# Splitting every matmul of a GRU block into four column groups of 32

## The chip, the cores and the metric

The kernel runs on one core of one Trainium2 chip. The metric is device time in microseconds of that core, from start to end of one execution. TensorE does the matrix products, VectorE (DVE) and ScalarE (ACT) the elementwise work, GpSimd (POOL) fills, copies and indirect transfers; the queue of SyncE (SP) issues the plain DMAs.

## What is computed

Two layers, each a recurrence over time followed by a mixture of experts, on x of shape (4, 256, 128). All is fp32. The first recurrence is a GRU over 256 steps and sets most of the time:

```python
def step(H, xs):
    xz, xr, xh = xs                       # input products, known ahead
    Z = sigmoid(xz + H @ Whz.T + bhz)
    R = sigmoid(xr + H @ Whr.T + bhr)
    H_tilda = tanh(xh + R * H @ Whh.T + bhh)
    H_new = Z * H + (1.0 - Z) * H_tilda
    Y = H_new @ Whq.T + bhq
    return (H_new, Y)
# layer 0: x = x + moe(Y), 8 experts of width 512, top 2, capacity 269 rows
# layer 1: causal conv, a diagonal linear recurrence, projection,
#          then 7 experts of width 352 (top 1) and one shared expert
```

## The kernel before

The state is kept transposed, features on the 128 partitions, so a step's product with a 128x128 weight matrix moves only four columns (the batch of 4). The 256 steps are eight blocks of 32 (`gru_block`). Block 0 is written out; blocks 1 to 7 are a hardware loop (`Fori(1, BLOCKS)`) on each engine.

The program has no scheduler: each engine's order is the order of the code, and the engines meet at counting semaphores. A step on TensorE is: the r gate's two products with `Q4` and `P2` (the state is written as a sum of these two, so that the half that is ready early can be multiplied early), one side matmul, the z gate's product with `G`, a filler `keep_warm(WARM_A)`, the candidate's product with `RH4`, a second side matmul, a filler `keep_warm(WARM_B)`. The side matmuls (`up`, `down`) are the layer's experts applied to the block before, 128 columns each, two per step. The fillers are bf16 products of a constant with 480 columns into a bank that nobody reads. In block 0 the side matmuls are fillers of 512 columns and, every fourth step, the input products of a later block (`x_products`), which ScalarE moves to the SBUF tile `xp`.

On ScalarE a step is tanh for r (`tr`), one gelu of the side work, tanh for z (`tz`), tanh for the candidate (`ht`). On VectorE it is `RH4` from `tr`, `Q4` from `tz`, the first half of the side work (`side(i, t, 0)`: every fourth step a 128x128 update of an expert sum), `P2` from `tz` and `ht`, the new state `G` from `Q4` and `P2`, and the second half of the side work. `RH4` is what the candidate's product waits for; `P2` is what the next step's r product waits for.

At a block's turn the input products of the next block are put into the three gate banks by a product with the identity: `inject(2, i)` at step 0, `inject(0, i + 1)` and `inject(1, i + 1)` at step 31. They read `xp` at a column offset that depends on the loop counter. After the loop the last block's experts run with the same `up` and `down`, interleaved with products and transposes of the next stage.

Each fp32 matmul of the code is two load/multiply pairs in the trace (LDWEIGHTS under PEld, MATMUL under PE), each bf16 one is one pair. The wait for a semaphore stands on the first load.

Of the kernel before, what the change touches and what calls it, by code (L numbers as in the profile page):

```python
# [53 lines left out]
HEAD = 192  # L54
GRP = 512
MPG = GRP // P

def adaln_ffn_kernel(nc, a, out):
    with ExitStack() as ctx:  # L60
        def sb(name, shape, dt=F32):
            return ctx.enter_context(nc.sbuf_tensor(name, shape, dt))
# [4 lines left out]
        def sem(name):  # L67
            return ctx.enter_context(nc.semaphore(name))
# [7 lines left out]
        ident = small[:, 11:11 + P]  # L76
        x_sb = small[:, 11 + P:]
        gw = sb("gw", [P, 7, P])
# [12 lines left out]
        wr_q, wr_p, wz_g, wh_rh, wq_g = (gws[:, k, :] for k in range(5))  # L91
        gb = sb("gb", [P, 3])
        xp = sb("xp", [P, 3, (BLOCKS + 1) * P])
        G = sb("G", [P, B, STEPS])
        Q4 = sb("Q4", [P, B])
        P2 = sb("P2", [P, B])
# [121 lines left out]
        xp_ps, xp_done = sem("xp_ps"), sem("xp_done")  # L218
# [74 lines left out]
        @block.gpsimd  # L293
        def _(pool):
            nc.gpsimd.memset(warm[:, :], 1.0).then_inc(warm_set, 1)  # L295
            nc.gpsimd.memset(xp[:, :, BLOCKS * P:], 0.0)
            nc.gpsimd.memset(x1p[:, :, 0:KCONV - 1], 0.0)
            nc.gpsimd.memset(hT[0][:, :, :], 0.0)
            nc.gpsimd.memset(hT[1][:, :, :], 0.0).then_inc(gelu_done, 1)
            nc.gpsimd.memset(oh_cur[0][:, :], 0.0)  # L300
            nc.gpsimd.memset(oh_cur[1][:, :], 0.0)
            nc.gpsimd.memset(A_cur[0][:, :], 0.0)
            nc.gpsimd.memset(A_cur[1][:, :], 0.0).then_inc(down_ps, 1)
            nc.gpsimd.memset(prob[:, :, :], -1.0)
            nc.gpsimd.memset(ones8[:, :], 1.0)
            nc.gpsimd.memset(vb[:, :, :, I1:], 0.0)
            nc.gpsimd.memset(zeros, 0.0)
            nc.gpsimd.memset(pref[:, 0:2, :], 0.0).then_inc(pool_set, 1)

            pool.wait_ge(keep_done, 7)  # L310
            for k in range(BLOCKS - 1):
                for c in range(2):
                    o = A[c][:, k + 1, :]
                    nc.gpsimd.tensor_scalar(o, o, kg[c][:, k:k + 1], None, ALU.mult).then_inc(mix, 1)  # L314
                pool.wait_ge(mix, 3 * k + 2)
                nc.gpsimd.tensor_tensor(A[0][:, k + 1, :], A[0][:, k + 1, :], A[1][:, k + 1, :], ALU.add).then_inc(mix, 1)

            pool.wait_ge(xc_stored, 16)
            pool.wait_ge(rows_known, 1)
            for j in range(SORTED):  # L320
                nc.gpsimd.indirect_dma_start(out=xs[:, j, :], out_offset=None, in_=xc_dram,  # L321
                                             in_offset=bass.IndirectOffsetOnAxis(source[:, j:j + 1], 0))\
                    .then_inc(xs_loaded[j], 16)

            pool.wait_ge(rows_known, 2)
            pool.wait_ge(stored, 48)
            for j in range(SORTED):
                pool.wait_ge(ys_done, j + 1)
                nc.gpsimd.indirect_dma_start(out=out, compute_op=ALU.add, out_offset=bass.IndirectOffsetOnAxis(target[:, j:j + 1], 0),  # L329
                                             in_=ys[:, j, :], in_offset=None).then_inc(returned, 16)  # L330

        @block.tensor
        def _(pe):
            def mm(o, lhsT, rhs, start=False, stop=False):
                return nc.tensor.matmul(o, lhsT, rhs, start=start, stop=stop, skip_group_check=True)  # L335

            def transpose(o, x, start=True):
                return nc.tensor.matmul(o, x, ident, start=start, stop=True, is_transpose=True, skip_group_check=True)  # L338

            def keep_warm(n):  # L340

                mm(ps_warm[:, 0:n], warm[:, 0:P], warm[:, 0:n], start=True, stop=True)

            def x_products(i):

                pe.wait_ge(in_x, 16)
                if i >= 2:
                    pe.wait_ge(xp_done, i - 1)
                for g in range(3):
                    last = mm(ps_misc[:, g * P:(g + 1) * P], gw[:, g, :], x_sb[:, i * P:(i + 1) * P],  # L350
                              start=(g == 0), stop=True)
                last.then_inc(xp_ps, 1)

            def inject(g, i):

                return mm(bank[g][:, 0:P], ident, xp[:, g, bass.ds(i * P, P)], start=True)

            def inject_first(g):

                mm(bank[g][:, 0:P], gw[:, g, :], x_sb[:, 0:P], start=True)  # L360
                mm(bank[g][:, 0:P], ident, gb[:, g:g + 1].to_broadcast([P, P]))

            def y_product(i):
                pe.wait_ge(g_rdy, i * STEPS + 1)
                mm(ps_misc[:, 0:P], wq_g, G[:, :, :].rearrange("p b t -> p (b t)"), start=True, stop=True)\
                    .then_inc(yt_ps, 1)

            def router_product(s):
                pe.wait_ge(yt_done, s)
                mm(ps_misc[:, 0:E0], yT[:, :], wg[:, :], start=True, stop=True).then_inc(lg_ps, 1)  # L370

            def up(s, e, c):
                if c == 0:
                    pe.wait_ge(gelu_done, gelu_cnt(s, e - 2))
                    if e == 0:
                        pe.wait_ge(yt_done, s)
                m = mm(ps_h[e % 2][:, c, :], w1[:, e, c * P:(c + 1) * P], yT[:, :], start=(c == 0), stop=True)
                if c == HC - 1:
                    m.then_inc(up_ps, 1)

            def down(s, e, c, o=ps_y, behind=1):
                if c == 0:
                    pe.wait_ge(gelu_done, gelu_cnt(s, e))
                    pe.wait_ge(acc_done, down_cnt(s, e - behind))
                m = mm(o, hT[e % 2][:, c, :], w2[:, e, c, :], start=(c == 0), stop=(c == HC - 1))
                if c == HC - 1:
                    m.then_inc(down_ps, 1)

# [16 lines left out]
            def gru_block(i, side):  # L405
                for t in range(STEPS):
                    n = i * STEPS + t
                    pe.wait_ge(q_rdy, n + 1)
                    mm(pre[0][:, :, t], wr_q, Q4[:, :])
                    pe.wait_ge(p_rdy, n + 1)  # L410
                    mm(pre[0][:, :, t], wr_p, P2[:, :]).then_inc(r_pre, 1)

                    if t == 0:

                        inject_first(2) if side is first_side else inject(2, i)
                    else:
                        side(i, t, 0)
                    pe.wait_ge(g_rdy, n + 1)
                    mm(pre[1][:, :, t], wz_g, G[:, :, (t - 1) % STEPS]).then_inc(z_pre, 1)  # L420
                    if t == 0 and side is not first_side:
                        y_product(i)
                    elif t == STEPS - 1:
                        pe.wait_ge(r_act, n + 1)
                        inject(0, i + 1)
                    else:
                        keep_warm(WARM_A)
                    pe.wait_ge(rh_rdy, n + 1)
                    mm(pre[2][:, :, t], wh_rh, RH4[:, :], stop=True).then_inc(h_pre, 1)
                    if t == 0:  # L430
                        side(i, 0, 0)
                    side(i, t, 1)
                    if t == STEPS - 1:
                        pe.wait_ge(z_act, n + 1)
                        inject(1, i + 1)
                    elif t not in (0, 1):
                        keep_warm(WARM_B)

# [352 lines left out]
        def _(dve):  # L791
# [93 lines left out]
            def gru_block(i, side):  # L885
                for t in range(STEPS):
# [2 lines left out]
                    dve.wait_ge(r_act, n + 1)  # L889
                    dve.wait_ge(g_rdy, n + 1)  # L890
                    V.scalar_tensor_tensor(out=RH4[:, :], in0=tr[:, :], scalar=1.0, in1=Gp, op0=ALU.add, op1=ALU.mult).then_inc(rh_rdy, 1)  # L891
                    dve.wait_ge(z_act, n + 1)
                    V.scalar_tensor_tensor(out=Q4[:, :], in0=tz[:, :], scalar=1.0, in1=Gp, op0=ALU.add, op1=ALU.mult).then_inc(q_rdy, 1)  # L893
                    side(i, t, 0)
                    dve.wait_ge(h_act, n + 1)
                    V.scalar_tensor_tensor(out=P2[:, :], in0=tz[:, :], scalar=-1.0, in1=ht[:, :], op0=ALU.add, op1=ALU.mult).then_inc(p_rdy, 1)  # L896
                    dve.wait_ge(p_rdy, n + 2)
# [301 lines left out]
```

## Time and profile before

| | us |
|---|---|
| median of 3 runs (lowest, highest) | 555.74 (555.59, 556.80) |
| span of the profiled execution | 554.8 |
| TensorE busy, multiplies / loads | 538.5 (97%) / 485.8 (88%) |
| VectorE / ScalarE / GpSimd busy | 272.2 / 238.2 / 51.3 |
| mean granted TensorE clock, as a share of full speed | 0.99 |

The profiled execution has no time of its own but its span, which is 0.9 us below the median of the runs. In the profile every matmul bears line L335, the helper `mm`, so groups are told apart by the tiles they read: `Q,gws`, `P,gws`, `G,gws` and `RH,gws` are the four recurrent products, `yT,w` and `w,hT` the side matmuls, `warm` the fillers. A busy TensorE row means that some multiply is in flight, not that the array is full.

### The profile page before, as it was taken

How to read it: one execution, taken by the hardware profiler on the slowest of the kernel's cores; microseconds unless marked ns; L12 is line 12 of the kernel's file. 1: busy time of each engine (PE TensorE's matmuls, PEld its weight loads, DVE VectorE, ACT ScalarE, POOL GpSimd, SP SyncE). 2: the span in 40 equal slices, each digit the busy share in tenths (PEclk: the TensorE clock that was granted, in tenths of full speed). 3: DMA queues.
4: the chain of work that ended last, by engine and by line, in shares of the span. 5: the costliest groups of instructions: out<-in, count | busy, mean ns of one | idle time of the engine just before them, and what ended most of it. 6: DMA issues, size and time to landing. Idle time of an engine off the chain costs nothing.

```text
span 554.8 us, 12875 instructions
## 1 busy us (share of the span) xinstructions
PE 538.5 (97%) x4236; PEld 485.8 (88%) x4246; DVE 272.2 (49%) x1468; ACT 238.2 (43%) x1124; POOL 51.3 (9%) x67
## 2 busy tenths in 40 slices
PE   9999999999999999999999999999999999998991
PEld 6777899999999999999999999999999998656991
DVE  2333355445544554455445544554455456857451
ACT  2333344444444444444444444444444445442550
POOL 3000000000000000000000000000000007002786
PEclk9999999999999999999999999999999999989997
DMA  8950000000000000000000000000000000001443
GB/s 317 339 194 1 0 2 2 2 1 0 0 0 0 0 0 0 0 0 0 0 0 0 0 0 0 0 0 0 0 0 0 0 0 2 1 25 45 74 38 33
DMA packets 9783, 14.93 MB, mean 27 GB/s; under 512 B 2304, under 2 KB 8576, under 8 KB 9120
## 3 DMA queue, kind: packets, MB, share of 16 engines
q1 hardware_dynamic: 7296, 12.80, 6.6%
q0 software_dynamic: 2464, 1.84, 3.0%
q8 instruction: 12, 0.20, 0.2%
q14 instruction: 11, 0.09, 0.1%
HBM read 11.75 MB, written 2.89 MB: 26 GB/s over the span
## 4 chain that ended last, share of the span: by engine, by line
PE 92%; POOL 3%; DVE 2%; issue 1%; ACT 1%; DMA 1%; POOLq 0%; DVEq 0%
PE bank L335 91%; POOL out L329 2%; PE bank L338 1%; DMA xs<-xc_rows,source 1%; DVE conv L964 1%; POOLq L60 0%; ACT xc L750 0%; POOL xs L321 0%; DVE A L864 0%; DVE conv L961 0%; DVE Yg L1011 0%; DVE U L1001 0%; DVE S L1005 0%; DVE Bg L998 0%; ACT Bt L736 0%
## 5 line engine op out<-in xcount | busy, mean ns | idle before, releaser
L335 PE MATMUL bank<-warm 128*128 128x480 bf16 (+1 forms) x558 | 197.8, 370 | 1.6 <-POOL warm L295 1.3
L704 ACT ACTIVATE tr<-bank 128x4 f32<-128x4 f32 x256 | 44.3, 173 | 187.8 <-PE bank L335 187.8
L335 PE MATMUL bank<-w,hT 128*128 128x128 f32 x528 | 113.8, 309 | 0.0
L335 PE MATMUL bank<-yT,w 128*128 128x128 f32 x512 | 113.6, 312 | 0.0
L335 PEld LDWEIGHTS bank<-Q,gws 128*128 128x128 f32 x512 | 95.1, 190 | 10.8 <-DVE Q L893 3.6
L335 PEld LDWEIGHTS bank<-RH,gws 128*128 128x128 f32 x512 | 76.3, 188 | 23.0 <-DVE RH L891 5.3
L674 ACT ACTIVATE hT<-bank,b 128x128 f32<-128x128 f32 x260 | 91.5, 364 | 10.6 <-PE bank L335 10.6
L891 DVE SCALAR_TENSOR_TENSOR RH<-tr,G 128x4 f32<-128x4 f32 x256 | 42.4, 165 | 105.6 <-ACT tr L704 105.5
L335 PE MATMUL bank<-P,gws 128*128 128x4 f32 x512 | 93.8, 254 | 0.0
L335 PE MATMUL bank<-RH,gws 128*128 128x4 f32 x512 | 87.6, 241 | 0.0
L335 PEld LDWEIGHTS bank<-warm 128*128 128x128 bf16 x568 | 79.7, 144 | 6.3 <-issue 3.0
L335 PEld LDWEIGHTS bank<-G,gws 128*128 128x128 f32 x528 | 81.8, 191 | 1.2 <-DVE G L900 0.3
L893 DVE SCALAR_TENSOR_TENSOR Q<-tz,G 128x4 f32<-128x4 f32 x256 | 42.4, 166 | 72.7 <-ACT tz L707 72.7
L335 PEld LDWEIGHTS bank<-P,gws 128*128 128x128 f32 x512 | 77.8, 192 | 0.0
L335 PEld LDWEIGHTS bank<-w,hT 128*128 128x128 f32 x528 | 77.2, 192 | 0.2
L335 PEld LDWEIGHTS bank<-yT,w 128*128 128x128 f32 x512 | 75.7, 192 | 0.7 <-issue 0.2
L335 PE MATMUL bank<-G,gws 128*128 128x4 f32 (+1 forms) x528 | 75.2, 215 | 0.6
L335 PE MATMUL bank<-Q,gws 128*128 128x4 f32 x512 | 73.6, 214 | 0.1
L709 ACT ACTIVATE ht<-bank 128x4 f32<-128x4 f32 x256 | 44.5, 174 | 60.2 <-PE bank L335 60.2
L896 DVE SCALAR_TENSOR_TENSOR P<-tz,ht 128x4 f32<-128x4 f32 x256 | 41.7, 163 | 47.7 <-ACT ht L709 47.2
L314 POOL TENSOR_SCALAR A<-A,kg 128x128 f32<-128x128 f32 x14 | 8.5, 619 | 455.2 <-DVE kg L941 455.2
L707 ACT ACTIVATE tz<-bank 128x4 f32<-128x4 f32 x256 | 44.4, 174 | 7.4 <-PE bank L335 4.7
(179 smaller groups left out, 422.7 us busy)
## 6 DMA issues: line engine op xcount, KB each, us to landing
v<-in_v SPq DMA_DIRECT2D x3, 1536.0 KB, 12.5
w<-in_w SPq DMA_DIRECT2D x2, 2048.0 KB, 11.7
out<-ys SPq DMA_DIRECT2D x1, 896.0 KB, 16.1
xc_rows<-xct SPq DMA_DIRECT2D x1, 516.0 KB, 4.4
out<-acc SPq DMA_DIRECT2D x2, 256.0 KB, 2.5
gw<-in_gw SPq DMA_DIRECT2D x1, 448.0 KB, 3.0
small<-in_small SPq DMA_DIRECT2D x1, 448.0 KB, 6.0
b<-in_b SPq DMA_DIRECT2D x1, 256.0 KB, 14.1
```

What stands on the lines that cost most here:

```text
L314: nc.gpsimd.tensor_scalar(o, o, kg[c][:, k:k + 1], None, ALU.mult).then_inc(mix, 1)
L329: nc.gpsimd.indirect_dma_start(out=out, compute_op=ALU.add, out_offset=bass.IndirectOffsetOnAxis(target[:, j:j + 1], 0), in_=ys[:, j, :], ...
L335: return nc.tensor.matmul(o, lhsT, rhs, start=start, stop=stop, skip_group_check=True)
L338: return nc.tensor.matmul(o, x, ident, start=start, stop=True, is_transpose=True, skip_group_check=True)
L674: g = nc.scalar.activation(hT[e % 2][:, c, :], ps_h[e % 2][:, c, :], ACT.Gelu_apprx_tanh, bias=b1[:, e, c:c + 1])
L704: nc.scalar.activation(tr[:, :], pre[0][:, :, t], ACT.Tanh, scale=0.5).then_inc(r_act, 1)
L707: nc.scalar.activation(tz[:, :], pre[1][:, :, t], ACT.Tanh, scale=0.5).then_inc(z_act, 1)
L709: nc.scalar.activation(ht[:, :], pre[2][:, :, t], ACT.Tanh).then_inc(h_act, 1)
L891: V.scalar_tensor_tensor(out=RH4[:, :], in0=tr[:, :], scalar=1.0, in1=Gp, op0=ALU.add, op1=ALU.mult).then_inc(rh_rdy, 1)
L893: V.scalar_tensor_tensor(out=Q4[:, :], in0=tz[:, :], scalar=1.0, in1=Gp, op0=ALU.add, op1=ALU.mult).then_inc(q_rdy, 1)
L896: V.scalar_tensor_tensor(out=P2[:, :], in0=tz[:, :], scalar=-1.0, in1=ht[:, :], op0=ALU.add, op1=ALU.mult).then_inc(p_rdy, 1)
L964: o = V.scalar_tensor_tensor(out=dst, in0=src, scalar=h0[:, k:k + 1], in1=dst, op0=ALU.mult, op1=ALU.add)
```

## The change

A helper `tiled` replaces `mm` in everything that the blocks issue. It issues one product as four: 32 columns of the stationary operand (32 output features) at a time, into PSUM partitions 0 to 31, 32 to 63, 64 to 95 and 96 to 127. The moving operand is the same for all four. A wait still stands on the first instruction alone and the semaphore is raised by the last. The fillers, side matmuls, injections, y and router products are all issued so; the last block's `up` and `down` too, since they share the functions. The matmuls of the stages behind stay as they are.

The injections no longer read `xp` at a computed offset. GpSimd copies the next block's 3x128 columns to a fixed tile `xp_next` once a block, after the block's first candidate product, and TensorE waits for the copy (`xp_moved`) at step 31.

On VectorE the first half of the side work moves from behind `Q4` to ahead of it.

```diff
+COLS = 32
+        xp_next = sb("xp_next", [P, 3, P])
...
+            for i in range(BLOCKS):
+                if i + 1 < BLOCKS:
+                    pool.wait_ge(xp_done, i + 1)
+                pool.wait_ge(h_pre, i * STEPS + 1)
+                nc.gpsimd.tensor_copy(xp_next[:, :, :], xp[:, :, (i + 1) * P:(i + 2) * P]).then_inc(xp_moved, 1)
...
+            def tiled(o, lhsT, rhs, start=False, stop=False):
+
+                for c in range(0, P, COLS):
+                    last = mm(o[c:c + COLS], lhsT[:, c:c + COLS], rhs, start, stop)
+                return last
...
-                mm(ps_warm[:, 0:n], warm[:, 0:P], warm[:, 0:n], start=True, stop=True)
+                tiled(ps_warm[:, 0:n], warm[:, 0:P], warm[:, 0:n], start=True, stop=True)
...
-            def inject(g, i):
-
-                return mm(bank[g][:, 0:P], ident, xp[:, g, bass.ds(i * P, P)], start=True)
+            def inject(g):
+
+                return tiled(bank[g][:, 0:P], ident, xp_next[:, g, :], start=True)
...
-                m = mm(ps_h[e % 2][:, c, :], w1[:, e, c * P:(c + 1) * P], yT[:, :], start=(c == 0), stop=True)
+                m = tiled(ps_h[e % 2][:, c, :], w1[:, e, c * P:(c + 1) * P], yT[:, :], start=(c == 0), stop=True)
...
-                    mm(pre[0][:, :, t], wr_p, P2[:, :]).then_inc(r_pre, 1)
+                    tiled(pre[0][:, :, t], wr_p, P2[:, :]).then_inc(r_pre, 1)
...
                     elif t == STEPS - 1:
                         pe.wait_ge(r_act, n + 1)
-                        inject(0, i + 1)
+                        pe.wait_ge(xp_moved, i + 1)
+                        inject(0)
...
                     V.scalar_tensor_tensor(out=RH4[:, :], in0=tr[:, :], scalar=1.0, in1=Gp, op0=ALU.add, op1=ALU.mult).then_inc(rh_rdy, 1)
+                    side(i, t, 0)
                     dve.wait_ge(z_act, n + 1)
                     V.scalar_tensor_tensor(out=Q4[:, :], in0=tz[:, :], scalar=1.0, in1=Gp, op0=ALU.add, op1=ALU.mult).then_inc(q_rdy, 1)
-                    side(i, t, 0)
```

How it stands on TensorE, first before, in a step of the looped blocks (`bank0` to `bank2` are the gates r, z and candidate, `bank3` the side work, `bank7` the filler's):

```order
L335 MATMUL bank0<-Q4,gws 128x4 [waits q_rdy]
L335 MATMUL bank0<-P2,gws 128x4 [waits p_rdy]
L335 MATMUL bank3<-yT,w1 128x128
L335 MATMUL bank1<-G,gws 128x4 [waits g_rdy]
L335 MATMUL bank7<-warm 128x480
L335 MATMUL bank2<-RH4,gws 128x4 [waits rh_rdy]
```

Then the change, on the same engine in a step of block 0, where the side matmul is a filler of 512 columns:

```order
L343 MATMUL bank0<-Q4,gws 32x4 [waits q_rdy]
L343 MATMUL bank0<-Q4,gws 32x4 x3
L343 MATMUL bank0<-P2,gws 32x4 [waits p_rdy]
L343 MATMUL bank0<-P2,gws 32x4 x3
L343 MATMUL bank7<-warm 32x512 x4
L343 MATMUL bank1<-G,gws 32x4 [waits g_rdy]
L343 MATMUL bank1<-G,gws 32x4 x3
L343 MATMUL bank7<-warm 32x480 x4
L343 MATMUL bank2<-RH4,gws 32x4 [waits rh_rdy]
L343 MATMUL bank2<-RH4,gws 32x4 x3
```

No product has changed its place; each has become four with 32 output features, the first with the wait.

On VectorE, a step with an update of an expert sum, before:

```order
L891 SCALAR_TENSOR_TENSOR RH4<-tr,G 128x4 [waits g_rdy,r_act]
L893 SCALAR_TENSOR_TENSOR Q4<-tz,G 128x4 [waits z_act]
L864 SCALAR_TENSOR_TENSOR A_cur0<-bank5,oh_cur0,A_cur0 128x128 [waits down_ps]
L896 SCALAR_TENSOR_TENSOR P2<-tz,ht 128x4 [waits h_act]
L897 REGISTER_ALU
```

and the change, same place:

```order
L906 SCALAR_TENSOR_TENSOR RH4<-tr,G 128x4 [waits g_rdy,r_act]
L879 SCALAR_TENSOR_TENSOR A_cur0<-bank5,oh_cur0,A_cur0 128x128 [waits down_ps]
L909 SCALAR_TENSOR_TENSOR Q4<-tz,G 128x4 [waits z_act]
L911 SCALAR_TENSOR_TENSOR P2<-tz,ht 128x4 [waits h_act]
L912 REGISTER_ALU
```

The update has moved past `Q4`; `P2` keeps its place behind both.

## Rows read from the trace of the kernel before

**Rows 1.** The page: share of the span that each engine is busy.
```profile
PE 538.5 (97%) x4236; PEld 485.8 (88%) x4246; DVE 272.2 (49%) x1468; ACT 238.2 (43%) x1124; POOL 51.3 (9%) x67
```
**Rows 2.** Busy time by stretch: us, busy (instructions) by engine, clock, DMA share, GB/s.
```profile
7.00:65.00 58.00, 57.30 (x407) 45.71 (x416) 19.49 (x122) 19.91 (x114) 0.00 (x0) 1.00 0.50 177
65.00:453.00 388.00, 388.00 (x3182) 365.34 (x3181) 191.97 (x1131) 176.05 (x906) 0.00 (x0) 1.00 0.00 0
453.00:475.00 22.00, 21.89 (x173) 19.74 (x172) 15.52 (x62) 11.17 (x39) 11.58 (x21) 1.00 0.01 1
```
**Rows 3.** Timeline of one looped step: start us, us, engine, line, what, idle before.
```profile
301.00 0.30 PEld L335 LDWEIGHTS bank<-RH,gws 128*128 128x128 f32 x2
301.05 0.34 PE L335 MATMUL bank<-RH,gws 128*128 128x4 f32 x2
301.22 0.30 PEld L335 LDWEIGHTS bank<-yT,w 128*128 128x128 f32 x2
...
301.42 0.17 ACT L709 ACTIVATE ht<-bank 128x4 f32<-128x4 f32 x1 [0.23 <-PE bank L335]
...
301.55 0.37 PE L335 MATMUL bank<-warm 128*128 128x480 bf16 x1
...
301.63 0.16 DVE L896 SCALAR_TENSOR_TENSOR P<-tz,ht 128x4 f32<-128x4 f32 x1 [0.23 <-ACT ht L709]
301.75 0.28 PE L335 MATMUL bank<-Q,gws 128*128 128x4 f32 x2
...
301.87 0.30 PEld L335 LDWEIGHTS bank<-P,gws 128*128 128x128 f32 x2
301.89 0.36 PE L335 MATMUL bank<-P,gws 128*128 128x4 f32 x2
...
302.29 0.17 ACT L704 ACTIVATE tr<-bank 128x4 f32<-128x4 f32 x1 [0.70 <-PE bank L335]
...
302.50 0.17 DVE L891 SCALAR_TENSOR_TENSOR RH<-tr,G 128x4 f32<-128x4 f32 x1 [0.21 <-ACT tr L704]
302.56 0.36 PE L335 MATMUL bank<-warm 128*128 128x480 bf16 x1
302.72 0.19 PEld L335 LDWEIGHTS bank<-RH,gws 128*128 128x128 f32 x1
```
**Rows 4.** Line L335's instructions: duration ns min/median/max.
```profile
L335 PE MATMUL bank<-Q,gws x512: 167/252/354, 6.7 to 451.8; 128*128 128x4 f32 x171
L335 PE MATMUL bank<-yT,w x512: 275/275/377, 70.8 to 471.8; 128*128 128x128 f32 x171
```
**Rows 5.** Timeline of nine small bf16 products behind a long one.
```profile
498.05 0.19 PE L335 MATMUL bank<-chosen,earlier_bf 128*128 128x64 bf16 x1
498.05 0.28 PEld L335 LDWEIGHTS bank<-chosen,warm 128*128 128x128 bf16 x8 [0.33 <-issue]
498.08 0.35 PE L335 MATMUL bank<-chosen,warm 128*128 128x64 bf16 x8
```
**Rows 6.** Instruction groups by shape: count, busy us, mean ns, idle before.
```profile
L335 PE MATMUL bank<-w,hT 128*128 128x128 f32 x528 | 113.8, 309 | 0.0
L335 PE MATMUL bank<-yT,w 128*128 128x128 f32 x512 | 113.6, 312 | 0.0
L335 PEld LDWEIGHTS bank<-chosen,warm 128*128 128x128 bf16 x8 | 0.3, 96 | 0.3 <-issue 0.3
```
**Rows 7.** Timeline of VectorE in a step with an update, and the step before it.
```profile
304.22 0.17 DVE L891 SCALAR_TENSOR_TENSOR RH<-tr,G 128x4 f32<-128x4 f32 x1 [0.21 <-ACT tr L704]
...
305.06 0.16 DVE L896 SCALAR_TENSOR_TENSOR P<-tz,ht 128x4 f32<-128x4 f32 x1 [0.24 <-ACT ht L709]
...
305.93 0.17 DVE L891 SCALAR_TENSOR_TENSOR RH<-tr,G 128x4 f32<-128x4 f32 x1 [0.30 <-ACT tr L704]
306.38 0.17 DVE L893 SCALAR_TENSOR_TENSOR Q<-tz,G 128x4 f32<-128x4 f32 x1 [0.28 <-ACT tz L707]
306.46 0.34 DVE L862 TENSOR_SCALAR A_cur<-bank,oh_cur 128x128 f32<-128x128 f32 x1
306.78 0.16 DVE L896 SCALAR_TENSOR_TENSOR P<-tz,ht 128x4 f32<-128x4 f32 x1
```
**Rows 8.** The page: the two instruction queues, one DMA issue's landing time, last.
```profile
q8 instruction: 12, 0.20, 0.2%
q14 instruction: 11, 0.09, 0.1%
...
out<-acc SPq DMA_DIRECT2D x2, 256.0 KB, 2.5
```
**Rows 9.** GpSimd's 128x128 multiplies after the loop: duration ns min/median/max.
```profile
L314 POOL TENSOR_SCALAR A<-A,kg x14: 592/602/774, 460.0 to 471.0; 128x128 f32<-128x128 f32 x14
```
**Rows 10.** Timeline of block 0: a step that waits for data.
```profile
21.00 0.17 DVE L891 SCALAR_TENSOR_TENSOR RH<-tr,G 128x4 f32<-128x4 f32 x1 [0.48 <-ACT tr L704]
21.22 0.30 PEld L335 LDWEIGHTS bank<-RH,gws 128*128 128x128 f32 x2 [0.18 <-DVE RH L891]
```

More of the change, by code:

```diff
@@ L217, in adaln_ffn_kernel @@
         weights_scaled, gbias_sum = sem("weights_scaled"), sem("gbias_sum")
-        xp_ps, xp_done = sem("xp_ps"), sem("xp_done")
+        xp_ps, xp_done, xp_moved = sem("xp_ps"), sem("xp_done"), sem("xp_moved")
         r_pre, z_pre, h_pre = sem("r_pre"), sem("z_pre"), sem("h_pre")
@@ L349, in x_products @@
                 for g in range(3):
-                    last = mm(ps_misc[:, g * P:(g + 1) * P], gw[:, g, :], x_sb[:, i * P:(i + 1) * P],
+                    last = tiled(ps_misc[:, g * P:(g + 1) * P], gw[:, g, :], x_sb[:, i * P:(i + 1) * P],
                               start=(g == 0), stop=True)
                 last.then_inc(xp_ps, 1)
-            def inject(g, i):
-                return mm(bank[g][:, 0:P], ident, xp[:, g, bass.ds(i * P, P)], start=True)
+            def inject(g):
+                return tiled(bank[g][:, 0:P], ident, xp_next[:, g, :], start=True)
             def inject_first(g):
-                mm(bank[g][:, 0:P], gw[:, g, :], x_sb[:, 0:P], start=True)
-                mm(bank[g][:, 0:P], ident, gb[:, g:g + 1].to_broadcast([P, P]))
+                tiled(bank[g][:, 0:P], gw[:, g, :], x_sb[:, 0:P], start=True)
+                tiled(bank[g][:, 0:P], ident, gb[:, g:g + 1].to_broadcast([P, P]))
             def y_product(i):
                 pe.wait_ge(g_rdy, i * STEPS + 1)
-                mm(ps_misc[:, 0:P], wq_g, G[:, :, :].rearrange("p b t -> p (b t)"), start=True, stop=True)\
+                tiled(ps_misc[:, 0:P], wq_g, G[:, :, :].rearrange("p b t -> p (b t)"), start=True, stop=True)\
                     .then_inc(yt_ps, 1)
@@ L369, in router_product @@
                 pe.wait_ge(yt_done, s)
-                mm(ps_misc[:, 0:E0], yT[:, :], wg[:, :], start=True, stop=True).then_inc(lg_ps, 1)
+                tiled(ps_misc[:, 0:E0], yT[:, :], wg[:, :], start=True, stop=True).then_inc(lg_ps, 1)
             def up(s, e, c):
@@ L384, in down @@
                     pe.wait_ge(acc_done, down_cnt(s, e - behind))
-                m = mm(o, hT[e % 2][:, c, :], w2[:, e, c, :], start=(c == 0), stop=(c == HC - 1))
+                m = tiled(o, hT[e % 2][:, c, :], w2[:, e, c, :], start=(c == 0), stop=(c == HC - 1))
                 if c == HC - 1:
@@ L408, in gru_block @@
                     pe.wait_ge(q_rdy, n + 1)
-                    mm(pre[0][:, :, t], wr_q, Q4[:, :])
+                    tiled(pre[0][:, :, t], wr_q, Q4[:, :])
                     pe.wait_ge(p_rdy, n + 1)
-                    mm(pre[0][:, :, t], wr_p, P2[:, :]).then_inc(r_pre, 1)
+                    tiled(pre[0][:, :, t], wr_p, P2[:, :]).then_inc(r_pre, 1)
                     if t == 0:
-                        inject_first(2) if side is first_side else inject(2, i)
+                        inject_first(2) if side is first_side else inject(2)
                     else:
@@ L419, in gru_block @@
                     pe.wait_ge(g_rdy, n + 1)
-                    mm(pre[1][:, :, t], wz_g, G[:, :, (t - 1) % STEPS]).then_inc(z_pre, 1)
+                    tiled(pre[1][:, :, t], wz_g, G[:, :, (t - 1) % STEPS]).then_inc(z_pre, 1)
                     if t == 0 and side is not first_side:
@@ L428, in gru_block @@
                     pe.wait_ge(rh_rdy, n + 1)
-                    mm(pre[2][:, :, t], wh_rh, RH4[:, :], stop=True).then_inc(h_pre, 1)
+                    tiled(pre[2][:, :, t], wh_rh, RH4[:, :], stop=True).then_inc(h_pre, 1)
                     if t == 0:
@@ L434, in gru_block @@
                         pe.wait_ge(z_act, n + 1)
-                        inject(1, i + 1)
+                        inject(1)
                     elif t not in (0, 1):
```

## The prediction

> **What bounds the kernel now.** I read the busy shares first. TensorE multiplies for 97% of the span [rows 1], which says little: in the looped blocks it is busy for 388.00 of 388.00 us, because fillers close every hole [rows 2]. These 388 us are 224 steps (7 blocks of 32), 1.73 us each, 70% of the time; block 0 takes another 58 us, the rest of the program about 100. So the question is what sets one step, and for that only the timeline of one step helps [rows 3]. It can be read in two ways, and both come to 1.72 us.
>
> As a queue of TensorE: two loads of one fp32 product take 0.30 us, one alone 0.19, so the second starts 0.11 behind the first. The 12 fp32 pairs of a step follow each other at 0.11 us; a filler holds the array 0.20 us (from 301.55 to the Q product at 301.75). 12 x 0.11 + 2 x 0.20 = 1.72.
>
> As a chain of data, from one RH load to the next: RH product 0.39 (301.00 to 301.39), hand-off 0.03, tanh 0.17, 0.04, P on VectorE 0.16, 0.08, P product 0.38 (301.87 to 302.25), 0.04, tanh 0.17, 0.04, RH on VectorE 0.17, 0.05. Sum 1.72. The only place in it where TensorE's queue shows is the 0.08 ahead of the P load; the hand-off to the RH load is 0.05, so the queue is worth 0.03 and the chain alone would be 1.69. Both have to get shorter for a step to get shorter. The 0.39 of a product in the chain is two loads of 0.11 and a multiply of 0.17, the shortest there is where the weights are in place [rows 4].
>
> **The change, part by part.** *Four column groups.* A step's 14 load/multiply pairs become 56. The trace of before has no product in a column group, so this is bounded. If a load is priced by its columns, 32 cost 0.11 / 4 = 0.03 us. If the four groups then work side by side, one group is through with an fp32 product in 0.03 + 0.03 + 0.17 = 0.23 us; the last group starts later by the issue of 12 instructions. The small bf16 products stand nearest: eight loads take 0.28 us, one 96 ns, so a pair comes every 26 ns [rows 5, 6], 13 ns an instruction, and 12 make 0.16. But there each load begins together with the multiply before it, so the 26 ns may be the load's own time and not the issue's. The issue therefore costs 0 to 0.16, and the product 0.23 to 0.39. Neither end is nearer to a row, and I take the middle, 0.08, which gives 0.31: 0.08 less than now, twice in the chain.
>
> In the queue, the side matmul moves 128 columns per pair and still needs 0.11 for each of its pairs, but for all groups at once; the fillers 0.20; the other eight pairs 0.03 each. 4 x 0.11 + 8 x 0.03 + 2 x 0.20 = 1.08 us, far below the chain, so the 0.03 of queue goes as well. What is late next is the chain itself: the step becomes 1.72 - 2 x 0.08 - 0.03 = 1.53 us. Savings: 224 x 0.19 = 43 us in the loop (0.03 to 0.33 a step with the bounds: 7 to 74). In block 0 the RH load waits for data with the load unit idle (0.18 us) [rows 10], so it is chain-bound too: 31 x 0.16 = 5 us (0 to 9).
>
> *VectorE's order.* Before, P follows RH by 0.85 us in a step with the update and by 0.84 in the step before it, so the update (0.34 us) ends just as `ht` comes [rows 7]: worth nothing today. With `ht` 0.08 earlier it would hold P back in 56 steps, some 4 us (56 x 0.08), which the move avoids. Ahead of Q it sits in the 0.28 us that VectorE waits for `tz` anyway; Q comes some 0.06 later and is wanted only when P is. Price 0.
>
> *The copy on GpSimd.* 3x128 columns, against 602 ns for 128: about 1.8 us, once a block [rows 9]. GpSimd does nothing in the loop [rows 2]. It waits for a product of step 0 and is waited for at step 31, some 50 us later: hidden. A stall would show only if it took over 45 us. It removes TensorE's address arithmetic for the injections, a few instructions a block: 0.
>
> *Program size.* A looped block is (3182 + 3181) / 7 = 909 loads and multiplies [rows 2] and becomes some 3640. In the loop the DMA engines move nothing [rows 2], and all instruction fetches of the program are 0.29 MB [rows 8], so the loop's code is fetched once and kept. Whether four times as much is kept, no row shows. If not, each of the six jumps back waits for a transfer; 2.5 us is the shortest landing in the page [rows 8], so 0 to 15 us; I take 10, nearer to the upper end, because four times the code is much. The Trainium skill, in "Runtime: NRT & Kernel Launch", section "Instruction fetch mechanics", gives TensorE room for 2048 instructions, refilled in order, and says that a jump to code not present stalls: by it the kept loop agrees with the trace, and the new loop would not fit, so that the term would not be 0.
>
> *After the loop.* `up` and `down` of the last block run in column groups between plain products. If going from one kind to the other lets the array run empty, that is one multiply latency, 0.17 us [rows 4], at some 16 places: 0 to 3 us; I take 2.
>
> Sum: 554.8 - 43 - 5 + 10 + 2 = 518.8 us of span; the runs' median lies 0.9 above the span, so 519.7, **520 us**.
>
> **The rivals.** *A: multiplies start in program order, loads run ahead.* Group 0's second pass of a side matmul must wait for its first pass's 0.11 us stream, and group 1's first pass stands behind it. A side matmul then costs 4 x 0.11 = 0.44 instead of 0.22, while a recurrent product falls to 4 x 0.03 = 0.13 (0.03 per group: the second load). The queue: 4 x 0.13 + 2 x 0.44 + 2 x 0.21 = 1.82, +0.10 a step, 22 us. Side matmuls outside: 528 + 512 pairs are 520 products [rows 6], 448 of them in the loop, 72 after it; with four injections and y products a block that is 100 more x 0.22 = 22 us. With the 12 us above, less 2 in block 0: 610 us. It decides where a side matmul costs more than 0.37. For it: in every row TensorE's starts are in order. Against: there is no other group in these rows that could overtake. The Trainium skill, "TensorE: Matmul & The Clock Gate", part 3 under "What overlaps and what doesn't", has multiplies as a strict FIFO in start and end, but loads pulled ahead; by it this rival would be the result.
>
> *B: nothing overlaps between groups, or the issue of 112 instructions a step is the bound.* Each pair takes its 0.03 and each side pair 0.03 + 0.11: 4 x 0.24 + 2 x 0.44 + 2 x 0.23 = 2.30 with the side loads hidden, +0.58 x 224 = 130; with 22 + 12 + 2: about 720 us. An issue of 17 to 20 ns an instruction ends at 1.9 to 2.3 us a step, 600 to 720. Against it stand the 13 ns of the small products, but they were a burst of 16 [rows 5].
>
> *C: the groups do overlap, but the issue eats it* (0.16, its upper bound): 555.7 - 7 + 12 = about 560, or 555 if the code is kept.
>
> **How the numbers follow.** The forecast 0.54, A 0.22, B 0.18, C 0.06. The forecast's own range is 485 to 550: 0.27 to 0.04 a step with its terms. The whole range has to take in A, so it is 485 to 625, and leaves out B and the forecast's best corner. Faster by over 0.2% (about what a measurement of this kernel can tell from no change) 0.54, within 0.2% 0.03, slower 0.43.
>
> **What would show it.** Right: the timeline of a looped step has starts of the four groups within some 0.1 us, RH load to `ht` falls from 0.42 to some 0.34, the loads' busy share falls, and the step is 1.5 us. VectorE and ScalarE wait less for TensorE. 
## The result and the profile after

| | us |
|---|---|
| changed kernel, median of 4 runs (lowest, highest) | 573.38 (572.23, 575.27) |
| kernel before, beside it, median of 4 runs | 555.66 (555.50, 556.80) |
| ratio, 95% interval | 1.032 (1.030 to 1.034) |
| span of the profiled execution | 573.4 (before 554.8) |

The medians in this document take in every execution; the ratios leave out three that took over 1.5% longer than the fastest of their run: one of ten of run 2 (740.3 us), one of four of run 4 (540.1 us) and one of five of run 10 (543.8 us).

The kernel became slower by 3.2%, where 520 us and "faster" had been forecast. The profile page of the changed kernel says where to look in three of its lines: the busy shares, the granted clock in 40 slices, and the instruction queues. They answer to [rows 1] and [rows 8].

```profile
PE 492.7 (86%) x15541; PEld 361.2 (63%) x15541; DVE 274.1 (48%) x1468; ACT 225.0 (39%) x1124; POOL 55.7 (10%) x75
...
PEclk9899999989998899989998999799979999989997
...
q8 instruction: 133, 2.18, 1.6%
q14 instruction: 11, 0.09, 0.1%
```

TensorE issues 3.7 times as many loads and multiplies and is busy for 46 us less: each product is shorter. But it is now idle in 14% of the span, the clock falls at even distances, and the queue that brings TensorE its code moves 2.18 MB instead of 0.20.

The waits of TensorE's load unit, summed (who waited for whom: us in total, times, longest us), first in the kernel before, then in the changed one:

```profile
PEld bank L335 <- issue: 12.7, 45, 1.1
PEld bank L335 <- DVE RH L891: 5.3, 30, 0.2
```

```profile
PEld bank L343 <- issue: 89.3, 152, 4.0
PEld bank L343 <- DVE RH L906: 43.1, 156, 0.3
```

Two things are new. The load unit waits 43 us for `RH`, as it should if TensorE's queue has become short and the chain of data sets the step. And it waits 89 us for "issue", which is for nothing that the profile shows.

Both stand side by side in the timeline of the changed kernel (start us, us, engine, line, what, idle before). First a step that nothing disturbs, from one load of the RH product to the next:

```profile
254.96 0.16 PEld L343 LDWEIGHTS bank<-RH,gws 128*32 128x32 f32 x8 [0.25 <-DVE RH L906]
254.96 0.24 PE L343 MATMUL bank<-RH,gws 128*32 128x4 f32 x8
...
255.05 0.41 PE L343 MATMUL bank<-yT,w 128*32 128x128 f32 x8
...
255.12 0.15 DVE L909 SCALAR_TENSOR_TENSOR Q<-tz,G 128x4 f32<-128x4 f32 x1
...
255.27 0.17 ACT L724 ACTIVATE ht<-bank 128x4 f32<-128x4 f32 x1 [0.23 <-PE bank L343]
...
255.48 0.16 DVE L911 SCALAR_TENSOR_TENSOR P<-tz,ht 128x4 f32<-128x4 f32 x1 [0.21 <-ACT ht L724]
...
255.70 0.16 PEld L343 LDWEIGHTS bank<-P,gws 128*32 128x32 f32 x8
...
256.01 0.17 ACT L719 ACTIVATE tr<-bank 128x4 f32<-128x4 f32 x1 [0.56 <-PE bank L343]
...
256.21 0.17 DVE L906 SCALAR_TENSOR_TENSOR RH<-tr,G 128x4 f32<-128x4 f32 x1
...
256.43 0.16 PEld L343 LDWEIGHTS bank<-RH,gws 128*32 128x32 f32 x8 [0.28 <-DVE RH L906]
```

From 254.96 to 256.43 is 1.47 us, where it was 1.72 [rows 3]. The eight loads of a product take 0.16 us together and one takes 0.11, so all eight begin within 0.05. From the first load to the tanh that reads the product it is 0.31 us in both products of the chain, where it was 0.42: 2 x 0.11, and the 0.03 of queue ahead of P, make the 0.25. The load unit now waits for `RH` in every such step.

Then the step before it, and the end of the block that follows:

```profile
253.06 0.17 DVE L915 SCALAR_TENSOR_TENSOR G<-Q,P 128x4 f32<-128x4 f32 x1
254.16 0.16 PEld L343 LDWEIGHTS bank<-Q,gws 128*32 128x32 f32 x8 [1.50 <-issue]
...
300.69 0.21 PEld L343 LDWEIGHTS bank<-Q,gws 128*32 128x32 f32 x8 [3.65 <-issue]
```

The row at 253.06 is the last that VectorE has to do for the step; it ends at 253.23, and TensorE starts Q, whose operand was there before that, only at 254.16. At the six jumps back the load unit stands still for 3.64 to 4.01 us. From 253 us to the end of this block there are 13 places where TensorE neither loads nor multiplies for over 0.05 us. Twelve of them, 0.06 to 1.1 us long, stand 252 to 254 loads and multiplies apart, which with the few register instructions between is some 256 instructions.

What comes after a hole at a jump is seen in the busy times by stretch (us, busy (instructions) of PE, PEld, DVE, ACT, POOL, clock, DMA share, GB/s), for the 6.8 us behind the one at 297 us and the rest of that block:

```profile
299.00:305.80 6.80, 5.11 (x160) 4.68 (x164) 2.18 (x11) 2.03 (x10) 0.51 (x1) 0.50 0.02 5
305.80:355.00 49.20, 44.32 (x1655) 31.77 (x1651) 25.00 (x149) 21.01 (x119) 0.00 (x0) 1.00 0.02 4
```

```profile
q8 instruction: 17, 0.28, 2.0%
```

where before it moved nothing [rows 2]. So the hypothesis for the runs: the looped block, 3679 TensorE instructions instead of 961, is fetched anew each time. I call it theory F. Its rivals: the irregular steps and the clock are the column groups' own doing (G), or the fetches cost only at the jump (F2, against a rate that TensorE outruns, F1).

### The profile page after: what moved, and what is told of

It is laid out like the page before. It is cut to its first block, busy times and chain, and to the rows that moved or that the text cites. A ratio compares the mean times of both kernels' runs of the same rounds, so it can differ in the third digit from the quotient of the medians.

```text
span 573.4 us, 35477 instructions
## 1 busy us (share of the span) xinstructions
PE 492.7 (86%) x15541; PEld 361.2 (63%) x15541; DVE 274.1 (48%) x1468; ACT 225.0 (39%) x1124; POOL 55.7 (10%) x75
## 3 DMA queue, kind: packets, MB, share of 16 engines
q8 instruction: 133, 2.18, 1.6%
## 4 chain that ended last, share of the span: by engine, by line
PE 79%; issue 12%; POOL 3%; DVE 2%; ACT 2%; DMA 1%; POOLq 0%; DVEq 0%
PE bank L343 78%; POOL out L337 3%; PE bank L352 1%; ACT xp L677 1%; DMA xs<-xc_rows,source 1%; DVE conv L979 1%; POOLq L61 0%; ACT xc L765 0%; POOL xs L329 0%; DVE conv L976 0%; DVE P L911 0%; DVE Q L909 0%; ACT tr L719 0%; DVE Yg L1026 0%; DVE x1p L966 0%
## 5 line engine op out<-in xcount | busy, mean ns | idle before, releaser
L343 PE MATMUL bank<-warm 128*32 128x480 bf16 (+1 forms) x2203 | 219.0, 381 | 4.7 <-issue 3.4
L343 PE MATMUL bank<-yT,w 128*32 128x128 f32 x2048 | 106.3, 281 | 5.2 <-issue 4.9
L343 PE MATMUL bank<-w,hT 128*32 128x128 f32 x2112 | 107.4, 288 | 0.2 <-issue 0.2
L343 PEld LDWEIGHTS bank<-Q,gws 128*32 128x32 f32 x2048 | 64.2, 113 | 61.7 <-issue 34.7
L343 PE MATMUL bank<-Q,gws 128*32 128x4 f32 x2048 | 62.9, 175 | 30.8 <-issue 29.8
L343 PEld LDWEIGHTS bank<-G,gws 128*32 128x32 f32 x2112 | 71.1, 115 | 14.0 <-issue 11.7
L343 PEld LDWEIGHTS bank<-warm 128*32 128x32 bf16 x2203 | 71.2, 100 | 10.5 <-issue 6.9
L343 PE MATMUL bank<-G,gws 128*32 128x4 f32 (+1 forms) x2112 | 68.5, 179 | 10.4 <-issue 9.8
L343 PE MATMUL bank<-P,gws 128*32 128x4 f32 x2048 | 67.7, 182 | 7.5 <-issue 5.5
L343 PE MATMUL bank<-RH,gws 128*32 128x4 f32 x2048 | 68.1, 182 | 6.4 <-issue 6.1
```

## The experiments

All times are medians beside runs of the kernel before on the same chip (555.2 to 556.0 us). The last column is the time from the first `tr` to the last, 255 steps, from the row of the 256 activations in each trace; the rest of the span takes 109 to 112 us in all of them. The counts of instructions are within one of what the traces hold between two jumps (962 before, 3678 in the change). The trace of run 10 is of the execution that took 543.8 us, so its last column does not go with its median.

| run | TensorE instructions in the looped block | median us | ratio to before (95%) | 255 steps, us |
|---|---|---|---|---|
| before | 961 | 555.7 | | 444.7 |
| the change | 3679 | 573.4 | 1.032 (1.030 to 1.034) | 463.5 |
| 1 groups of 64 | 1867 | 549.2 | 0.987 (0.982 to 0.991) | 438.8 |
| 2 one group of 128 | 961 | 556.7 | 1.002 (1.001 to 1.003) | 445.7 |
| 3 change, no loop | written out | 541.7 | 0.976 (0.973 to 0.979) | 428.1 |
| 4 change, quarter fillers | 3325 | 537.2 | 0.962 (0.954 to 0.970) | 424.7 |
| 5 groups of 64, no loop | written out | 504.0 | 0.907 (0.905 to 0.909) | 393.0 |
| 6 quarter fillers, no loop | written out | 506.1 | 0.909 (0.905 to 0.912) | 394.9 |
| 7 before, fillers in ten pieces | 2025 | 1021.5 | 1.838 (1.834 to 1.841) | 911.1 |
| 8 as 5, old order on VectorE | written out | 503.5 | 0.906 (0.904 to 0.907) | 393.2 |
| 9 before, no loop | written out | 554.9 | 0.998 (0.997 to 0.999) | 443.9 |
| 10 groups of 64, half fillers | 1749 | 510.9 | 0.915 (0.909 to 0.921) | 432.6 (of 543.8) |
| 11 as 10, no loop | written out | 504.1 | 0.906 (0.905 to 0.908) | 393.2 |
| 12 mixed, no loop | written out | 795.9 (one execution) | | 681.9 |

**1. Half as many groups.**

```diff
-COLS = 32
+COLS = 64
```

> The change with groups of 64 columns instead of 32, two to a product. Theory F (code fetching): the changed kernel's undisturbed step is 1.47 us, and what it loses, it loses waiting for instructions, since its looped block of some 3680 TensorE instructions is fetched anew each time. With two groups the looped block has 1867. If that is kept like the 961 of before, the instruction queue moves nothing in the loop, the steps are all alike, at 0.28 to 0.30 us a product in the chain (two loads of 0.055 and 0.17) 1.50 to 1.57 us, and the total is 505 to 520 us. If it is just too long to be kept, one hole of 3 to 4 us at each of six jumps and about 535 us. Rival G (the groups themselves are irregular, or the lower granted clock is their doing): steps of 1.5 to 2.5 us remain and the time is at or above that of before, 555 us.

549.2 us, neither the 505 to 520 nor quite the 535. Undisturbed steps are 1.51 us and come in unbroken rows, so there is nothing irregular in column groups as such. The loop is not kept: in one block the instruction queue moves

```profile
q8 instruction: 9, 0.15, 1.1%
```

and the only holes stand at the jumps, as here in the timeline:

```profile
220.79 0.30 PEld L343 LDWEIGHTS bank<-Q,gws 128*64 128x64 f32 x4 [3.09 <-issue]
```

What it has over my 535 is the clock. The 223 steps between the first and the last `tr` of the looped blocks take 48 us more than 223 x 1.513. The six steps with a jump have 21 of these, the other steps in which the granted clock is 0.50 have 27, and all the rest 0.2. Over the 340 us of most of the loop the mean clock is 0.89:

```profile
60.00:400.00 340.00, 321.40 (x5508) 273.62 (x5505) 165.49 (x977) 139.87 (x784) 3.55 (x7) 0.89 0.01 3
```

**2. One group.**

```diff
-COLS = 32
+COLS = 128
```

> The change with one group of 128 columns: all of it but the splitting (the copy by GpSimd, the fixed tile, the order on VectorE). Both theories: the splitting alone moves the time, so this is the kernel before within 0.3%, 554 to 557 us, step 1.72 us. If the copy or the order cost something of their own, it shows here as more than 557.

556.7 us, ratio 1.002. All of the change but the splitting costs about a microsecond.

**3. The loop written out.**

```diff
-            with pe.Fori(1, BLOCKS) as i:
+            for i in range(1, BLOCKS):
                 gru_block(i, side)
```

> The change with TensorE's loop over blocks 1 to 7 written out, so that nothing is jumped back to; ScalarE and VectorE keep their loops. Theory F1 (each fetch of 256 instructions takes about 3.6 us and the next begins only then, so TensorE can't be fed faster than that): the 3.4 us holes at the block ends and the falls of the clock behind them go, the holes at every 256 instructions stay; a block as the first looped one without its last hole, about 52 us, total 530 to 545 us. Theory F2 (only the jump is dear, the holes inside a block are its after-effect): all steps 1.47 us, 224 x 1.47 = 330 us, total 490 to 505 us. Rival G: no change, 573 us.

541.7 us, inside F1's range and far from F2's 505. The jumps' holes and the clock's falls in the loop are gone; TensorE still waits 57 us for issue:

```profile
PEld bank L343 <- issue: 56.6, 120, 2.7
PEld bank L343 <- DVE RH L906: 56.2, 209, 0.4
```

```profile
70.80:434.00 363.20, 337.53 (x12614) 241.15 (x12610) 190.00 (x1123) 155.42 (x899) 3.55 (x7) 1.00 0.02 4
```

The 223 steps between the first and the last `tr` of blocks 1 to 7 take 363.5 us, 52.2 for a block of 32, and a block is 3679 / 256 = 14.4 fetches: 3.6 us a fetch, 14 ns an instruction. That is the rate at which TensorE gets its code; the packets of the instruction queue bear it out, 3.7 us apart in the median. The undisturbed step wants 115 instructions in 1.47 us, 3.3 us for 256. The shortfall is the 35 us between 363.5 and 223 x 1.474 = 328.7.

**4. A quarter of each filler.**

```diff
-                tiled(ps_warm[:, 0:n], warm[:, 0:P], warm[:, 0:n], start=True, stop=True)
+                mm(ps_warm[0:COLS, 0:n], warm[:, 0:COLS], warm[:, 0:n], start=True, stop=True)
```

> The change with its fillers in one column group only (one product of 32x480 instead of four), loop kept: 100 TensorE instructions a step instead of 112; leaves no part of the result out. Theory F1: a step takes 100/256 of a fetch, 1.41 us, just under the chain's 1.47, so the holes inside a block nearly vanish and those at the jumps stay: 224 x 1.5 and 6 x 4 us, 530 to 545 us, if the granted clock holds. Rival H: the quarter filler leaves the array too idle and the clock falls to half for long stretches; then steps of over 1.6 us with the clock at 0.5.

537.2 us. 3325 instructions are 13.0 fetches, 46.8 us a block at 3.6, just under the 47.2 of 32 steps, so the blocks should nearly keep the chain's pace. They do: the steps that have neither a jump nor the half clock are 6 us in all over 1.47 each, where those of the change are 40 us over. The holes at the jumps and the half clock behind them stay.

**5. Both: fewer instructions and no jump.** The edits of 1 and 3 together.

> Groups of 64 columns and TensorE's loop written out. Two groups need 56 TensorE instructions a step, 256 last over 6.9 us; a fetch of 256 came every 3.4 to 3.9 us when TensorE was hungriest. Theory F1 (code fetching: a rate while running, a wait at a jump back): no holes at all, every step 1.51 us, blocks 1 to 7 at 48.6 us each instead of 50 to 60 us with the loop, granted clock 1.00 in them: 6 + 54 + 340 + 104 = 504 us, 500 to 508. Rival G' (the falls of the clock in the looped version come from the column groups' low activity): the clock still falls in blocks 1 to 7 and steps of over 2 us follow each fall, 530 us or more.

504.0 us, where 504 was expected; 9.3% faster than the kernel before. Clock and traffic in the loop:

```profile
60.00:400.00 340.00, 338.79 (x6328) 279.83 (x6326) 189.93 (x1124) 154.19 (x902) 3.55 (x7) 1.00 0.01 2
```

The code still streams (63 fetches in the whole program), but 1867 instructions a block are wanted in 48.7 us and arrive in 26. The same column groups at the same density keep the clock at 1.00: its falls in run 1 came from the holes, not from the groups.

**6. The edits of 3 and 4 together.**

> The change with fillers in one column group only and TensorE's loop written out: both remedies of the two runs before together; leaves no part of the result out. Theory F1: 100 instructions a step need 3.77 us for 256, just over a fetch; few holes, none at jumps; 47 to 49 us for blocks 1 to 7 each, total 505 to 518 us, block 0 still with its holes while the weights load. Rival H (a quarter of a filler is too little): clock falls in blocks 1 to 7 without a hole ahead of them.

506.1 us. Steps are 1.47 instead of the 1.51 of run 5, but the supply is on the edge:

```profile
PEld bank L343 <- DVE RH L906: 67.0, 236, 0.4
PEld bank L343 <- issue: 24.3, 65, 2.5
```

Block 0 takes 56.9 us here and 53.7 in run 5. The four groups' shorter step and their hunger for code cancel.

**7. The kernel before, with a longer loop.** Meant to show the jump's hole without column groups.

```diff
-                mm(ps_warm[:, 0:n], warm[:, 0:P], warm[:, 0:n], start=True, stop=True)
+                for c in range(0, n, 48):
+                    mm(ps_warm[:, c:min(c + 48, n)], warm[:, 0:P], warm[:, c:min(c + 48, n)], start=(c == 0), stop=True)
```

> The kernel before, with no column groups, its fillers of 480 columns cut into ten pieces of 48, which makes the looped block 2025 TensorE instructions instead of 961. Theory F1: the loop is no longer kept (1867 were not): instruction fetches all through the loop, a hole of 3 to 4 us at each of six jumps and half clock for some us after them; between them no holes, since 64 instructions a step of over 1.7 us need 6.9 us for 256. Step 1.72 to 1.90 us by what ten pieces cost, plus 25 to 50 us for the jumps: 580 to 640 us. Rival G (the holes belong to column groups): no hole at the jumps, all steps alike.

1021.5 us, a miss: the granted clock is 0.50 from 18.7 us to the end of the recurrence, and a step takes 3.52 us:

```profile
120.00:917.00 797.00, 782.78 (x6866) 768.44 (x6864) 193.14 (x1122) 174.82 (x896) 0.00 (x0) 0.50 0.01 1
```

The time says nothing on the loop, but the trace does: plain 128-column products, and at the jump the same hole. The row before and the row of it:

```profile
459.34 0.55 PEld L335 LDWEIGHTS bank<-xp,small 128*128 128x128 f32 x2
462.62 0.50 PEld L335 LDWEIGHTS bank<-Q,gws 128*128 128x128 f32 x2 [2.73 <-issue]
```

All six jumps back have it, 2.4 to 2.8 us of idle load unit. So it belongs to the length of the loop (2025 instructions) and not to the groups.

**8. The old order on VectorE**, in the kernel of run 5, where no hole covers a difference.

```diff
-                    side(i, t, 0)
                     dve.wait_ge(z_act, n + 1)
                     V.scalar_tensor_tensor(out=Q4[:, :], in0=tz[:, :], scalar=1.0, in1=Gp, op0=ALU.add, op1=ALU.mult).then_inc(q_rdy, 1)
+                    side(i, t, 0)
```

> As the run with 64 columns and no loop, but with the order on VectorE as before the change: the update of an expert sum behind Q and ahead of P. My sum had it at some 4 us: P comes later in the 56 steps with an update by what the candidate's tanh is earlier than before (0.1 us), so steps of about 1.6 us among those of 1.51, 2 to 6 us in all against the run with the new order. Rival: the update still ends ahead of the tanh, no difference, within 0.2%.

503.5 against 504.0 us: no difference, the rival. A step with the update, and the next without:

```profile
240.84 0.17 DVE L906 SCALAR_TENSOR_TENSOR RH<-tr,G 128x4 f32<-128x4 f32 x1 [0.39 <-ACT tr L719]
241.18 0.17 DVE L908 SCALAR_TENSOR_TENSOR Q<-tz,G 128x4 f32<-128x4 f32 x1 [0.17 <-ACT tz L722]
241.26 0.34 DVE L879 SCALAR_TENSOR_TENSOR A_cur<-bank,oh_cur,A_cur 128x128 f32<-128x128 f32 x1
241.60 0.16 DVE L911 SCALAR_TENSOR_TENSOR P<-tz,ht 128x4 f32<-128x4 f32 x1
...
242.35 0.16 DVE L906 SCALAR_TENSOR_TENSOR RH<-tr,G 128x4 f32<-128x4 f32 x1
...
243.11 0.16 DVE L911 SCALAR_TENSOR_TENSOR P<-tz,ht 128x4 f32<-128x4 f32 x1 [0.25 <-ACT ht L724]
```

P follows RH by 0.76 us in both. Q comes earlier too (0.34 us behind RH, before 0.45 [rows 7]), since `tz` does, and so the update still ends in time. This is shown with groups of 64; with groups of 32 no run has the old order.

**9. The kernel before with the loop written out**, the edit of 3.

> The kernel before with TensorE's loop written out and nothing else. Control: if the gain of the written-out versions comes from shorter products and the loop only cost what the fetches cost, this is the kernel before within 0.3% (28 instructions a step, 256 in 15 us, a fetch takes 3.7), 554 to 557 us, steps 1.72. Rival: the written-out loop itself saves register work, and the time falls below 550.

554.9 us. The 51 us of run 5 are the column groups' and not the missing loop's.

**10 and 11. Where the limit lies.** Groups of 64, fillers in one of the two, with the loop and without.

> 64 columns, fillers in one group of 64, loop kept: 1749 TensorE instructions in the looped block; leaves no part of the result out. Where the limit of what is kept lies: 961 were kept, 1867 not. If 1749 is kept: no instruction traffic in the loop, no holes, all steps 1.51, 500 to 506 us. If not: a hole of 3 to 4 us at each of six jumps and the clock behind them, 535 to 550 us.

> As the last one with the loop written out: 52 instructions a step. Theory: the chain of data sets the step, 1.51 us with 64 columns, so fewer instructions save nothing and the time is that with whole fillers, 502 to 506 us. Rival H: a filler that fills half of the columns leaves too little activity, the clock falls in blocks 1 to 7, 510 us or more.

Without the loop 504.1 us, as with whole fillers: the granted clock is 1.00 from 7.4 to 440.9 us, and the chain sets the step. With the loop of 1749 instructions the five times were 504.2, 510.9, 510.9, 511.0 and 543.8 us. The profiled execution is that of 543.8; in it the loop is fetched anew and the jumps have their holes:

```profile
60.00:439.00 379.00, 352.46 (x5902) 297.74 (x5900) 189.87 (x1123) 158.92 (x900) 3.55 (x7) 0.94 0.01 3
```

The others have no trace. 504.2 is what a kept loop would give, so the limit may lie near 1750 and depend on something that differs between executions. That stays open.

**12. Column groups in the recurrent products only**, all else plain, loop written out:

```diff
-                tiled(ps_warm[:, 0:n], warm[:, 0:P], warm[:, 0:n], start=True, stop=True)
+                mm(ps_warm[:, 0:n], warm[:, 0:P], warm[:, 0:n], start=True, stop=True)
...
-                m = tiled(ps_h[e % 2][:, c, :], w1[:, e, c * P:(c + 1) * P], yT[:, :], start=(c == 0), stop=True)
+                m = mm(ps_h[e % 2][:, c, :], w1[:, e, c * P:(c + 1) * P], yT[:, :], start=(c == 0), stop=True)
```

(the other products that are not recurrent likewise).

> Only the four recurrent products of a step in groups of 32; side matmuls, fillers and injections plain, loop written out. Seven switches a step between the two kinds, six of them between neighbours. Theory D (a switch lets the array run empty, some 0.17 us each): the step is 1.474 plus 6 x 0.1 to 0.17, 2.1 to 2.5 us, total 640 to 740 us. Rival: a switch is free, and the step is 1.47 to 1.55 us, total about 510 us.

795.9 us. Up to 197 us the clock is full and a step takes 1.95 us, 0.47 over the 1.47, 0.08 for each if all of it is put down to the six switches: theory D (a switch lets the array run empty), at half to three quarters of the price that I gave. That each switch costs this is not shown by itself. Then the clock falls and stays down until the recurrence ends, and a step takes 3.13:

```profile
68.00:190.00 122.00, 122.00 (x2401) 79.92 (x2400) 55.09 (x318) 49.46 (x253) 1.02 (x2) 1.00 0.01 3
200.00:690.00 490.00, 490.00 (x5950) 296.90 (x5949) 135.59 (x785) 123.05 (x629) 2.03 (x4) 0.50 0.01 2
```

TensorE counts as busy all through both stretches, so this row cannot warn of it.

## Why the prediction was wrong

*The two readings of a step* were right. With its queue shortened, TensorE waits for `RH`, and the step is what the chain gives.

*The product in column groups* had the right mechanism, and its gain was under-rated. I took the middle of 0.23 to 0.39 us, 0.08 less than before. The runs show 0.11 less from the first load to the tanh (0.31 instead of 0.42), so 0.28, and 0.05 of that is the time over which the starts of the eight loads are spread: the term for the issue was 0.05 us and not 0.08, and the rest of the product was as I had it. The step fell by 0.25 us, not 0.19, to 1.47 instead of 1.53.

*Rivals A and B* are excluded by the same rows. Eight loads begin within 0.05 us, where B had 0.03 from each to the next. The side matmul's eight multiplies at 255.05 are through in 0.41 us where one takes 0.27, so they start within 0.14 us, where A had 0.44. What A rests on, that multiplies start in program order, does not hold between column groups. The product at 249.20 us is cut by the end of a fetch (its fourth group is 252 loads and multiplies ahead of the hole at 254.16), so that its last group comes late:

```profile
249.20 0.44 PE L343 MATMUL bank<-RH,gws 128*32 128x4 f32 x7
...
249.45 0.31 PE L343 MATMUL bank<-yT,w 128*32 128x128 f32 x3
...
249.50 0.17 PE L343 MATMUL bank<-RH,gws 128*32 128x4 f32 x1
```

The last pass of the RH product starts at 249.50, behind the first passes of three groups of the side matmul, which the program has after it. The strict order of starts for which the prediction names the Trainium skill does not hold here.

*Program size* is the step that failed. I had seen that the loop's code was kept before and would perhaps not be kept now, and priced that as six waits of a landing time, 10 us. Three things were missing. First, the supply has a rate. I compared 112 instructions a step with what TensorE can issue and never with what can be fetched: at 3.6 us for 256 instructions the code of a block arrives in 52.2 us and is wanted in 47.2, 35 us over seven blocks (run 3). Second, a jump's hole is 3.64 to 4.01 us and not the 2.5 of a data transfer, 22 us for six. Third, behind each of these holes the granted clock is 0.50, for 3.4 us behind the first and for 6.8 us behind the others. In all the term was 72 us in the looped blocks: they took 400.5 us from the first `tr` in them to the last, against 223 x 1.474 = 328.7. The steps with a jump have 22 us of it, the other steps at half clock 10, and the rest, in which only the supply is short, 40. Had the sum had 72 in place of 10 and 56 in place of 43, it would have come to a span of 568 and the right side. Nor is a loop of up to 2048 instructions safe, the room for which the prediction names the Trainium skill: the 1867 of run 1 were fetched anew.

*Block 0* was to gain 5 us and lost 3 (63.1 against 59.8 us from its first `tr` to the next block's). Two holes stand in it while the weights load, of 2.65 and 3.64 us, and at each the granted clock is 0.50 for 3.4 us. The second is in this row of the changed kernel:

```profile
25.95 0.14 PEld L343 LDWEIGHTS bank<-G,gws 128*32 128x32 f32 x3 [3.64 <-issue]
```

With groups of 64 there are none and the block takes 53.7 us, 6 less than before. That term, too, was right for a kernel that has its code. That the loading transfers delay the fetches is likely: the instruction packets come 5.1 to 7.7 us apart up to 35 us and nearly all 3.3 to 4.6 us apart after that. But no run separates it.

*VectorE's order and the copy on GpSimd*: priced 0, and together about 1 us in run 2. The copy takes 0.51 us and not 1.8. The 4 us that the order was to avoid do not exist with groups of 64 (run 8): I moved `ht` earlier in my sum and left `tz` and Q where they were.

*After the loop*: 2 us were set down for switches between plain and split products; the time behind the last `tr` went from 102.5 to 103.5 us.

*Chances.* The range, 485 to 625 us, held the time, but only because it had to take in rival A, which is not what happened: that is luck, and the side was wrong. The prediction named the true signs (traffic in the instruction queue, a hole every 32 steps) and gave them to a term of 10 us, not to a rival of their own. As a rival it would have needed one division, instructions a block by the rate of the fetches. That rate cannot be read from the kernel before, which is never short of code: its four fetches in block 1, 14 to 16 us apart, only show that it asks for no more. I should have kept the price open upward.

## What to carry over

When an edit multiplies the instructions of an engine, count them per microsecond and per loop body, and look at the instruction queue in the page: a loop whose code moves nothing is kept, one whose code moves pays at the jump, with an idle behind which the granted clock was 0.50 in every run that had it. Column groups shorten a small fp32 product by a quarter when they are used for everything nearby; take the widest group that gives the gain (here 64: a step of 1.51 us for half the instructions of 32's 1.47), and write the loop out where it can't be kept. Hold both readings of a step, the queue and the chain, side by side, since only what shortens both shortens the step.

## What the runs showed of the hardware

- TensorE's code arrives at 3.6 us for 256 instructions (14 ns each; run 3) once the program no longer stays resident, and the packets of its instruction queue are as far apart in the loop of the change as in the straight code of run 3 (median 3.7 us in blocks 1 to 7). Such a packet takes 1.0 us in the DMA engines; why the next one comes only so late, no run shows. A loop of 961 instructions is kept; loops of 1867, 2025, 3325 and 3679 are not, and one of 1749 was not in the execution that has a trace.
- A jump back to code that is not there leaves TensorE's load unit idle for 2.4 to 4.8 us (2.4 to 2.8 in run 7, 3.1 to 3.6 in run 1, 3.6 to 4.0 in the change, 4.4 to 4.8 in run 10). Behind it the granted clock was 0.50 for 3.4 to 23.9 us.
- Column groups run side by side with their loads and both passes of an fp32 product. In the product at 249.20 us three groups had started both passes before the fourth group's first: the program has the two passes of a group together, and yet the second of one group does not hold up the first of the next (the first passes of the three start at 249.198, 249.204 and 249.211, their second ones at 249.250, 249.257 and 249.263).
- A step that goes six times from plain to split products or back took 0.47 us more than one that is split throughout, and after 130 us of such steps the granted clock fell to 0.50 though the profile had TensorE busy without a gap (run 12).
- With each filler in ten products of 48 columns the granted clock was 0.50 over the 797 us of the looped blocks (run 7). With each filler one product of 480 columns in a single group it was 1.00 over them, with groups of 32 (run 6) and of 64 (run 11).
